# A two-layer interaction network: parts of w0 made behind chunk 0, and chunk 1 begun with a granule of layer 1

## Chip, core and metric

One core of one Trainium2 chip. The metric is the device time of one launch in microseconds, as the median of several runs. The engines are named as the profile names them: PE is TensorE, DVE is VectorE, ACT is ScalarE, POOL is GpSimd, SP is SyncE, which issues the DMAs here.

## The reference

512 samples have 32 fields of 32 numbers. Two layers multiply hidden rows with the fields, pair by pair, and contract the products with a weight; a third layer does so with one output. Each layer's output goes through a bias and relu, and part of it is summed over the 32 numbers as a result.

```python
h = x
for i, (W, b) in enumerate(zip(Ws, bs)):          # W0 (128, 32*32), W1 (128, 64*32), W2 (1, 64*32)
    O, H = W.shape[0], h.shape[1]
    z = jnp.einsum('bhd,bmd,ohm->bod', h, x, W.reshape(O, H, F))
    z = jax.nn.relu(z + b[None, :, None])
    if i < n_layers - 1:
        h, direct = z[:, :O // 2, :], z[:, O // 2:, :]
    else:
        direct = z
    directs.append(direct)
return jnp.sum(jnp.concatenate(directs, axis=1), axis=-1)
```

## The kernel before

The samples and their numbers form 16,384 columns, cut into 32 chunks of 512. A chunk needs 4 tiles of products and a short stacked tile for layer 0 and 16 tiles for layer 1, each 128 rows by 512 columns. They are made in granules of four tiles: in loop step i, granule 0 is layer 0 of chunk i+1, and granules 1 to 4 are layer 1 of chunk i. A granule is written here as i/j. Layer 0 of chunks 0 and 1 is done ahead of the loop, in `opening`.

A granule goes through the engines like this. DVE multiplies field tiles from SBUF with `h1` or, for layer 0, with the fields held in `shared`; both lie in PSUM (`multiply`, L405). One tile of granules 1 to 3 has its product in PSUM (`prod_d`, L413). Some of the tiles are split for a faster matmul: ACT makes `hi`, a rounded copy (L587, L595), POOL subtracts it to make `lo` (L577), and for the tile in PSUM DVE makes `lo_d` (L419). PE then does an unsplit tile in fp32 (L288) or a split one as three fp32r matmuls: `hi` with w_hi, `hi` with w_lo, `lo` with w_hi (L293, L294, L305; L298, L299, L301 for the tile in PSUM). `contract` puts them in this order: fp32 tiles, `hi`, `hi_d`, `lo_d`, and `lo` last.

The weights have parts of that kind too. `w0_hi` is made by one ACT instruction (L663), `w0_lo` by one POOL instruction (L563), and rows 32 to 63 of the last two tiles of `w0_hi`, which serve the stacked tile, are turned into a low part by one DVE instruction (L481). Both operands of L563 and L481 lie in SBUF, and so do both operands of the products of `opening` (L439). In the kernel before, these three instructions come ahead of chunk 0's work. They are first used by granule 1/0.

Each engine works through its own program in order, with semaphores between them; the order below is written out by hand. In loop step 1 DVE does granule 1/0 first, then 1/1, its tile in PSUM, 1/2, the stacked product (L449), `lo_d` of 1/1, the low part of the stack (L455), and on. For granule 1/0 the fields of chunk 2 must be in `shared`: ACT copies them there from the near tiles (`copy_fields`, L655), at the end of its work on chunk 0. Later ACT copies the first half of the pair (`copy_pair`, L601) to the same place. SP issues the opening's loads without a wait, then the second pair, two parts of `x_cols` and the identity once the first stacked product is made, and then the loop's loads: near tiles of chunk i+2 after granule i/1, the other tiles of chunk i+1 after granules i/2 to i/4. Dummy matmuls on zeros (`IDLE_PRODUCTS`, L324) fill waits of PE in the opening: 13 and 2 in that of chunk 0, 2 in that of chunk 1.

Of the kernel before, what the change touches and what calls it, by code (L numbers as in the profile page):

```python
# [5 lines left out]
F32 = mybir.dt.float32  # L6
F32R = mybir.dt.float32r
ALU = mybir.AluOpType
# [4 lines left out]
FIELDS = 32  # L13
# [12 lines left out]
GROUP = 4  # L26
# [29 lines left out]
IDLE_PRODUCTS = ((13, 0, 2, 0), (0, 2, 0, 0))  # L56
# [15 lines left out]
def granule(i, j):  # L72

    return 1 + GRANULES * i + j if i >= 0 else 0


def cin_kernel(nc, x_near, x_other, x_pair, x_cols, w0, w1, ident, out):
# [4 lines left out]

    def number(i, j):

        return granule(i, j) - (i == last)
# [6 lines left out]
    def splits_to(i, j):  # L92

        return sum(split(a, b) > 0 for a in range(i + 1) for b in range(a == last, GRANULES) if a < i or b <= j)

    with ExitStack() as ctx:
# [69 lines left out]
        w_hi_ready = sem("w_hi_ready")  # L166
# [43 lines left out]
        def _(sp):  # L210
# [41 lines left out]
            sp.wait_ge(stack_prod_ready, 1)  # L252
            load_pair(1, slice(0, STACKED))
            load_xt(0)
            load_xt(1)
            sp.dma_start(idents[:, :], ident).then_inc(final_loaded, 16)
            for i in range(chunks):
                if i + XN_RING <= last:
                    sp.wait_ge(prod_ready, number(i, 1) + 1)
                    if dve_split(i, 1):  # L260
                        sp.wait_ge(prod_d_ready, dve_number(i, 1))
                    load_near(i + XN_RING)
                for j in range(2, GRANULES):
                    if i < last:
                        sp.wait_ge(prod_ready, number(i, j) + 1)
                        if dve_split(i, j):
                            sp.wait_ge(prod_d_ready, dve_number(i, j))
                        load_other(i + 1, j)
                if i % 2 and (i + 3) // 2 < pairs:
                    sp.wait_ge(stack_prod_ready, (i + 3) // 2)  # L270
                    load_pair((i + 3) // 2, slice(0, STACKED))
                if i % 2 and 3 <= i and (i - 3) // 2 + 2 < pairs:
                    p = (i - 3) // 2
                    sp.wait_ge(v_ready, p + 1)
                    load_xt(p + 2)
# [5 lines left out]
        def _(pe):  # L281
# [75 lines left out]

            for i in range(chunks):
                if i == 0:

                    opening(1, u)
                elif i < last:

                    left = i + 1 if i > 1 else 1
                    pe.wait_ge(h1_ready, 2 * left)
                    pe.wait_ge(direct0_ready, left)
                    if i == 1:
                        pe.wait_ge(w0_lo_ready, 2)
                    layer0(i, acc0)
                    pe.wait_ge(stack_lo_ready, (i + 1) // 2)  # L370
                    pe.matmul(acc0[:, :], w0_hi[0:STACKED, GROUP + (i + 1) % 2, :], stack[:, :], start=False,  # L371
                              stop=True).then_inc(granule_done, 1)
                if i > 1:

                    pe.wait_ge(h2_ready, i - 1)
                    pe.wait_ge(direct1_ready, i - 1)
                for j in range(1, GRANULES):
# [22 lines left out]
        def _(dve):  # L400
# [63 lines left out]
            def use_u(p):  # L464
                dve.wait_ge(xt_loaded[p % 2], 16 * (p // 2 + 1))
                dve.wait_ge(u_ready, p + 1)
                if p:
# [11 lines left out]
            mid = slice(FIELDS, 2 * FIELDS)  # L479
            dve.wait_ge(w_hi_ready, 1)  # L480
            dve.tensor_tensor(w0_hi[mid, GROUP:, :], w0a[mid, GROUP:, :], w0_hi[mid, GROUP:, :].bitcast(F32),  # L481
                              ALU.subtract).then_inc(w0_lo_ready, 1)
# [23 lines left out]
            for i in range(chunks):  # L506
                if i % 2:
                    if 0 < i < last:
                        layer0(i)
                    layer1(i, 1)  # L510
                    layer1_d(i, 1)
                    layer1(i, 2)
# [48 lines left out]
        def _(pool):  # L561
            pool.wait_ge(w_hi_ready, 1)
            pool.tensor_tensor(w0_lo[:, :, :], w0a[:, 0:SPLIT[0], :], w0_hi[:, 0:SPLIT[0], :].bitcast(F32),  # L563
                               ALU.subtract).then_inc(w0_lo_ready, 1)
            for i in range(chunks):
                for j in range(i == last, GRANULES):
                    if i == 0 and j in (1, 3):
                        pool.wait_ge(w_hi_ready, 2 + j // 2)
                        for quarter in range(j - 1, j + 1):
                            some = slice(quarter * GROUP, (quarter + 1) * GROUP)  # L570
                            pool.tensor_tensor(w1_lo[:, some, :], w1s[:, some, :], w1_hi[:, some, :].bitcast(F32),
                                               ALU.subtract).then_inc(w1_lo_ready, 1)
# [8 lines left out]
        def _(act):  # L581
# [75 lines left out]
            def w1_hi_half(half):  # L657
                some = slice(half * T1 // 2, (half + 1) * T1 // 2)
                act.wait_ge(w1_loaded[half], 16)
                act.activation(w1_hi[:, some, :], w1s[:, some, :], ACT.Copy).then_inc(w_hi_ready, 1)  # L660

            act.wait_ge(w0_summed, 2)
            act.activation(w0_hi[:, :, :], w0a[:, :, :], ACT.Copy).then_inc(w_hi_ready, 1)  # L663
            leave_hidden0(0)
            for i in range(chunks):
                if i == 0:
# [7 lines left out]
                    make_hi(0, 4)  # L674
                    copy_fields(2)
                elif i % 2:
# [114 lines left out]
```

## Time and profile before

| | us |
|---|---|
| runs, median of 3 | 513.45 |
| lowest, highest | 511.74, 513.73 |
| profiled execution, its own time | 512.46 |
| its span, first to last instruction | 510.7 |
| PE busy, share of the span | 499.7, 98% |
| POOL busy | 480.3, 94% |
| DVE busy | 477.2, 93% |
| ACT busy | 396.1, 78% |
| DMA, share of 16 engines | 81.5% |

The profile is of one execution. Busy time is a sum over the whole span; what an engine waits for in a stretch is read from waits, windows and timelines. In a timeline, times count from the span's start, a number behind x joins instructions of a kind, and the bracket tells how long the engine was idle ahead and what ended that. A matmul's end is modelled, so one that follows another may be shown overlapping it.

### The profile page before, as it was taken

What the parts mean: (1) busy time and instruction counts of PE and PEld (TensorE: products, weight loads), DVE (VectorE), ACT (ScalarE), POOL (GpSimd) and SP (SyncE); (2) the same over time, 40 slices, a digit from 0 to 9 for tenths busy, and PEclk for the clock granted to TensorE, in tenths of its full rate; (3) what the DMA queues carried; (4) which work ended last, traced back from release to release, by engine and by line L of the source; (5) the groups of instructions that cost most, each with busy time, mean ns of one, the idle gap of its engine ahead of it and who ended that gap; (6) DMA issues with size and microseconds to landing.
All of it is one profiled execution on the core that took longest, in us unless ns stands there. A gap on an engine that the chain in (4) does not pass through costs nothing.

```text
span 510.7 us, 6050 instructions
## 1 busy us (share of the span) xinstructions
PE 499.7 (98%) x1986; PEld 361.5 (71%) x1986; DVE 477.2 (93%) x440; ACT 396.1 (78%) x477; POOL 480.3 (94%) x167
## 2 busy tenths in 40 slices
PE   7989999999999999999999999999999999999996
PEld 5446767777777777777777777777777777777774
DVE  4879999999999999999999999999999999999882
ACT  1658887969879697887969788796987879788761
POOL 0678999999999999999999999999999999999992
PEclk9999999999999999999999999999999999999998
DMA  8998888888897878898898889978888888987600
GB/s 311 394 408 292 340 321 321 290 314 332 289 355 266 315 298 307 326 343 322 282 323 296 296 343 335 322 277 325 316 289 349 311 312 304 308 332 276 244 4 21
DMA packets 23646, 153.32 MB, mean 300 GB/s; under 512 B 2688, under 2 KB 4864, under 8 KB 7488
## 3 DMA queue, kind: packets, MB, share of 16 engines
q1 hardware_dynamic: 23616, 152.94, 81.5%
q8 instruction: 16, 0.26, 0.2%
q14 instruction: 14, 0.11, 0.1%
HBM read 152.67 MB, written 0.26 MB: 299 GB/s over the span
## 4 chain that ended last, share of the span: by engine, by line
PE 89%; DVE 4%; DMA 4%; issue 1%; ACT 1%; POOL 1%; SPq 0%; DVEq 0%
PE acc L288 20%; PE acc L305 17%; PE acc L293 17%; PE acc L294 17%; PE acc L299 4%; PE acc L298 4%; PE acc L301 4%; PE u L342 3%; DVE prod L405 3%; DMA xo<-in_x_other 2%; DMA xn<-in_x_near 1%; PE acc L371 1%; POOL lo L577 1%; PE acc L331 0%; ACT hi L587 0%
## 5 line engine op out<-in xcount | busy, mean ns | idle before, releaser
L577 POOL TENSOR_TENSOR lo<-prod,hi 128x1536 fp32r<-128x1536 f32 (+2 forms) x158 | 474.2, 3078 | 6.0 <-ACT hi L587 5.7
L587 ACT ACTIVATE hi<-prod 128x1536 fp32r<-128x1536 f32 (+2 forms) x158 | 205.8, 1303 | 38.2 <-DVE prod L405 37.3
L293 PE MATMUL acc<-hi,w_hi 128*128 128x512 f32 x407 | 211.1, 519 | 0.3 <-ACT hi L587 0.3
L405 DVE TENSOR_TENSOR prod<-xo,h 128x1536 f32<-128x1536 f32 (+1 forms) x96 | 186.1, 1938 | 2.7 <-DMA xo<-in_x_other 1.4
L294 PE MATMUL acc<-hi,w_lo 128*128 128x512 f32 x407 | 159.7, 392 | 0.0
L305 PE MATMUL acc<-lo,w_hi 128*128 128x512 f32 x407 | 119.4, 393 | 2.3 <-POOL lo L577 2.3
L293 PEld LDWEIGHTS acc<-hi,w_hi 128*128 128x128 f32 x407 | 76.4, 188 | 43.9 <-issue 26.7
L294 PEld LDWEIGHTS acc<-hi,w_lo 128*128 128x128 f32 x407 | 76.6, 188 | 42.1 <-issue 30.3
L288 PE MATMUL acc<-prod,w1s 128*128 128x512 f32 x204 | 104.2, 596 | 0.0
L305 PEld LDWEIGHTS acc<-lo,w_hi 128*128 128x128 f32 x407 | 76.1, 188 | 20.7 <-POOL lo L577 3.9
L405 DVE TENSOR_TENSOR prod<-xn,shared 128x2048 f32<-128x2048 f32 x30 | 68.3, 2278 | 3.8 <-ACT shared L655 3.8
L419 DVE TENSOR_TENSOR lo_d<-prod_d,hi_d 128x512 fp32r<-128x512 f32 x93 | 63.6, 684 | 1.1 <-ACT hi_d L595 1.0
L595 ACT ACTIVATE hi_d<-prod_d 128x512 fp32r<-128x512 f32 x93 | 55.3, 595 | 5.1 <-DVE prod_d L413 3.8
L405 DVE TENSOR_TENSOR prod<-xn,h 128x1536 f32<-128x1536 f32 (+1 forms) x32 | 56.5, 1764 | 1.4 <-PE acc L305 1.1
L413 DVE TENSOR_TENSOR prod_d<-xo,h 128x512 f32<-128x512 f32 x62 | 43.2, 696 | 5.7 <-DVE lo_d L419 0.5
L620 ACT ACTIVATE h<-acc,w_small 64x512 f32<-64x512 f32 x62 | 40.0, 645 | 8.0 <-PE acc L333 4.8
L288 PEld LDWEIGHTS acc<-prod,w1s 128*128 128x128 f32 x204 | 37.3, 189 | 9.9 <-issue 3.2
L655 ACT ACTIVATE shared<-xn 128x512 f32<-128x512 f32 x30 | 18.0, 601 | 33.1 <-DMA xn<-in_x_near 32.0
L299 PE MATMUL acc<-hi_d,w_lo 128*128 128x512 f32 x93 | 36.4, 392 | 0.0
L298 PE MATMUL acc<-hi_d,w_hi 128*128 128x512 f32 x93 | 36.3, 390 | 0.0
L301 PE MATMUL acc<-lo_d,w_hi 128*128 128x512 f32 x93 | 36.2, 389 | 0.0
L288 PE MATMUL acc<-prod,w_small 128*128 128x512 f32 x60 | 30.8, 594 | 0.6 <-issue 0.5
(54 smaller groups left out, 324.0 us busy)
## 6 DMA issues: line engine op xcount, KB each, us to landing
xo<-in_x_other SPq DMA_DIRECT2D x96, 1024.0 KB, 5.2
xn<-in_x_near SPq DMA_DIRECT2D x30, 1280.0 KB, 5.5
xp<-in_x_pair SPq DMA_DIRECT2D x15, 384.0 KB, 7.8
xt<-in_x_cols SPq DMA_DIRECT2D x16, 128.0 KB, 7.7
xn<-in_x_near SPq DMA_DIRECT2D x2, 768.0 KB, 6.7
xn<-in_x_near SPq DMA_DIRECT2D x2, 512.0 KB, 7.2
w1s<-in_w SPq DMA_DIRECT2D x2, 512.0 KB, 11.2
w_small<-in_w SPq DMA_DIRECT2D x1, 547.5 KB, 5.5
```

Source lines behind the costliest of these rows:

```text
L288: mm = pe.matmul(acc[:, :], w[t], prod[:, place(j), t, :], start=closes[0] and t == parts, stop=closes[1] and not parts and t == GROUP - 1)
L293: pe.matmul(acc[:, :], w_hi[t], hi[j][:, t, :], start=False, stop=False)
L294: pe.matmul(acc[:, :], w_lo[t], hi[j][:, t, :], start=False, stop=False)
L298: pe.matmul(acc[:, :], w_hi[whole], hi_d[:, at, :], start=False, stop=False)
L299: pe.matmul(acc[:, :], w_lo[whole], hi_d[:, at, :], start=False, stop=False)
L301: pe.matmul(acc[:, :], w_hi[whole], lo_d[:, at, :], start=False, stop=False)
L305: mm = pe.matmul(acc[:, :], w_hi[t], lo[j][:, t, :], start=False, stop=closes[1] and t == parts - 1)
L405: dve.tensor_tensor(prod[:, place(j), 0:whole, :], fields[:, 0:whole, :], by.unsqueeze(1).broadcast_to([P, whole, CHUNK]), ALU.mult).then_ ...
L419: dve.tensor_tensor(lo_d[:, dve_place(j), :], prod_d[:, :], hi_d[:, dve_place(j), :].bitcast(F32), ALU.subtract).then_inc(lo_d_ready, 1)
L577: pool.tensor_tensor(lo[j][:, some, :], prod[:, place(j), some, :], hi[j][:, some, :].bitcast(F32), ALU.subtract).then_inc(lo_ready, 1)
L587: act.activation(hi[j][:, some, :], prod[:, place(j), some, :], ACT.Copy).then_inc(hi_ready, 1)
L595: act.activation(hi_d[:, dve_place(j), :], prod_d[:, :], ACT.Copy).then_inc(hi_d_ready, 1)
```

## The change

The order of granules becomes a function: (1, 0, 2, 3, 4) in loop step 1, as before in all others. Numbers of granules, on which the semaphores count, follow it. The three instructions that make w0's parts move: ACT's to the end of its work on chunk 0, POOL's to the start of loop step 1, DVE's behind granule 1/0 in loop step 1. The semaphore `w_hi_ready` becomes two. In loop step 1 ACT does `hi` and `hi_d` of 1/1, then the copy of the fields, then `hi` of 1/0, the copy of the pair and the stack's high part at once. SP issues the second pair behind the near tiles of chunk 2, and `x_cols` and the identity at the end of its step 1. The two dummy products in the opening of chunk 1 go.

```diff
-IDLE_PRODUCTS = ((13, 0, 2, 0), (0, 2, 0, 0))
+IDLE_PRODUCTS = ((13, 0, 2, 0), (0, 0, 0, 0))
...
+    def order(i):
+        return (1, 0, 2, 3, 4) if i == 1 else tuple(range(i == last, GRANULES))
...
     def number(i, j):
-        return granule(i, j) - (i == last)
+        return 1 + GRANULES * i + order(i).index(j) if i >= 0 else 0
...
@@ sync
-            sp.wait_ge(stack_prod_ready, 1)
-            load_pair(1, slice(0, STACKED))
-            load_xt(0)
-            load_xt(1)
-            sp.dma_start(idents[:, :], ident).then_inc(final_loaded, 16)
             for i in range(chunks):
...
                     load_near(i + XN_RING)
+                if i == 0:
+                    sp.wait_ge(stack_prod_ready, 1)
+                    load_pair(1, slice(0, STACKED))
                 for j in range(2, GRANULES):
...
+                if i == 1:
+                    load_xt(0)
+                    load_xt(1)
+                    sp.dma_start(idents[:, :], ident).then_inc(final_loaded, 16)
...
@@ tensor
+            opening(1, u)
             for i in range(chunks):
-                if i == 0:
-                    opening(1, u)
-                elif i < last:
...
+                for j in order(i):
+                    if j == 0:
+                        if i:
+                            layer0_next(i)
+                        continue
...
@@ vector
             dve.tensor_tensor(first_stack[:, :], xp[0:FIELDS, 0, :], xp[0:FIELDS, 1, :],
                               ALU.mult).then_inc(stack_prod_ready, 1)
-            mid = slice(FIELDS, 2 * FIELDS)
-            dve.wait_ge(w_hi_ready, 1)
-            dve.tensor_tensor(w0_hi[mid, GROUP:, :], w0a[mid, GROUP:, :], w0_hi[mid, GROUP:, :].bitcast(F32),
-                              ALU.subtract).then_inc(w0_lo_ready, 1)
             opening(1)
...
                 if i % 2:
-                    if 0 < i < last:
+                    if 1 < i < last:
                         layer0(i)
                     layer1(i, 1)
                     layer1_d(i, 1)
+                    if i == 1:
+                        layer0(i)
+                        mid = slice(FIELDS, 2 * FIELDS)
+                        dve.wait_ge(w0_hi_ready, 1)
+                        dve.tensor_tensor(w0_hi[mid, GROUP:, :], w0a[mid, GROUP:, :], w0_hi[mid, GROUP:, :].bitcast(F32),
+                                          ALU.subtract).then_inc(w0_lo_ready, 1)
                     layer1(i, 2)
...
@@ gpsimd
-            pool.wait_ge(w_hi_ready, 1)
-            pool.tensor_tensor(w0_lo[:, :, :], w0a[:, 0:SPLIT[0], :], w0_hi[:, 0:SPLIT[0], :].bitcast(F32),
-                               ALU.subtract).then_inc(w0_lo_ready, 1)
             for i in range(chunks):
-                for j in range(i == last, GRANULES):
+                if i == 1:
+                    pool.wait_ge(w0_hi_ready, 1)
+                    pool.tensor_tensor(w0_lo[:, :, :], w0a[:, 0:SPLIT[0], :], w0_hi[:, 0:SPLIT[0], :].bitcast(F32),
+                                       ALU.subtract).then_inc(w0_lo_ready, 1)
+                for j in order(i):
...
@@ scalar
-            act.wait_ge(w0_summed, 2)
-            act.activation(w0_hi[:, :, :], w0a[:, :, :], ACT.Copy).then_inc(w_hi_ready, 1)
+            act.wait_ge(w0_loaded[1], 16)
             leave_hidden0(0)
...
                     make_hi(0, 4)
+                    act.wait_ge(w0_summed, 2)
+                    act.activation(w0_hi[:, :, :], w0a[:, :, :], ACT.Copy).then_inc(w0_hi_ready, 1)
+                elif i == 1:
+                    make_hi(i, 1)
+                    make_hi_d(i, 1)
                     copy_fields(2)
+                    make_hi(i, 0)
+                    copy_pair(1)
+                    make_stack_hi(1)
+                    leave_direct0(i)
+                    make_hi(i, 2)
+                    make_hi_d(i, 2)
...
```

## Rows read from the trace of the kernel before

**Rows 1.** TensorE's waits, whole run: who, for whom, us in total, times, longest.

```profile
PE acc L305 <- POOL lo L577: 2.3, 2, 1.9
PE acc L331 <- DVE prod L439: 1.2, 1, 1.2
```

**Rows 2.** Windows of 20 us: length, busy us (instructions) per engine, PEclk, DMA share, GB/s.

```profile
140.00:160.00 20.00, 19.89 (x83) 14.47 (x82) 18.91 (x18) 16.23 (x21) 19.86 (x7) 1.00 0.82 303
```

**Rows 3.** The chain that ended last, by time: start us, us, what.

```profile
45.01 2.28 DVE prod L405
...
47.31 1.50 ACT hi L587
...
48.88 3.52 POOL lo L577
...
52.44 0.97 PE acc L305 x3
```

**Rows 4.** Timeline of DVE: start us, us, instruction, count, idle ahead and its cause.

```profile
5.18 1.29 DVE L439 TENSOR_TENSOR prod<-xn 128x512 f32<-128x512 f32 x2 [4.18 <-DMA xn<-in_x_near]
...
8.96 2.02 DVE L439 TENSOR_TENSOR prod<-xn 128x512 f32<-128x512 f32 x2 [1.08 <-DMA xn<-in_x_near]
...
11.60 0.41 DVE L481 TENSOR_TENSOR w_hi<-w_small,w_hi 32x256 fp32r<-32x256 f32 x1
...
14.92 2.29 DVE L405 TENSOR_TENSOR prod<-xn,h 128x2048 f32<-128x2048 f32 x1 [0.34 <-ACT h L620]
...
23.05 2.29 DVE L405 TENSOR_TENSOR prod<-xo,h 128x2048 f32<-128x2048 f32 x1 [0.48 <-DMA xo<-in_x_other]
29.09 2.29 DVE L405 TENSOR_TENSOR prod<-xn,shared 128x2048 f32<-128x2048 f32 x1 [3.76 <-ACT shared L655]
31.30 1.75 DVE L405 TENSOR_TENSOR prod<-xn,h 128x1536 f32<-128x1536 f32 x1
32.96 0.69 DVE L413 TENSOR_TENSOR prod_d<-xn,h 128x512 f32<-128x512 f32 x1
33.56 1.75 DVE L405 TENSOR_TENSOR prod<-xo,h 128x1536 f32<-128x1536 f32 x1
```

**Rows 5.** Timeline of ACT, 4 to 50 us.

```profile
7.91 0.84 ACT L663 ACTIVATE w_hi<-w_small 128x768 fp32r<-128x768 f32 x1 [5.89 <-DVE w_small L430]
...
25.37 1.06 ACT L587 ACTIVATE hi<-prod 128x1024 fp32r<-128x1024 f32 x1 [0.36 <-DVE prod L405]
28.40 0.60 ACT L655 ACTIVATE shared<-xn 128x512 f32<-128x512 f32 x1 [1.98 <-DMA xn<-in_x_near]
...
41.02 1.04 ACT L587 ACTIVATE hi<-prod 128x1024 fp32r<-128x1024 f32 x1
41.96 0.58 ACT L595 ACTIVATE hi_d<-prod_d 128x512 fp32r<-128x512 f32 x1
```

**Rows 6.** Timeline of POOL, 0 to 120 us.

```profile
8.83 0.99 POOL L563 TENSOR_TENSOR w_lo<-w_small,w_hi 128x384 fp32r<-128x384 f32 x1 [8.39 <-ACT w_hi L663]
...
20.57 2.39 POOL L577 TENSOR_TENSOR lo<-prod,hi 128x1024 fp32r<-128x1024 f32 x1 [0.89 <-ACT hi L587]
22.90 2.54 POOL L571 TENSOR_TENSOR w_lo<-w1s,w_hi 128x512 fp32r<-128x512 f32 x2
25.39 4.71 POOL L577 TENSOR_TENSOR lo<-prod,hi 128x1024 fp32r<-128x1024 f32 x2
32.98 8.20 POOL L577 TENSOR_TENSOR lo<-prod,hi 128x1536 fp32r<-128x1536 f32 x3 [2.88 <-ACT hi L587]
```

**Rows 7.** Windows of chosen stretches; the last number is what DMA moved in GB/s.

```profile
25.00:30.00 5.00, 5.00 (x16) 2.59 (x15) 1.24 (x2) 1.66 (x3) 5.00 (x3) 1.00 1.02 425
...
48.00:52.00 4.00, 4.00 (x15) 2.36 (x13) 3.90 (x5) 3.22 (x4) 3.87 (x2) 1.00 0.74 197
```

**Rows 8.** Timeline of TensorE's matmuls, 0 to 55 us.

```profile
14.41 0.61 PE L324 MATMUL prod_d<-v 128*128 128x128 f32 x4
...
36.51 0.96 PE L305 MATMUL acc<-lo,w_hi 128*128 128x512 f32 x3 [1.90 <-POOL lo L577]
```

More of the change, by code:

```diff
@@ L69, in dve_place @@
     return DVE_GRANULES.index(j)
-def granule(i, j):
-    return 1 + GRANULES * i + j if i >= 0 else 0
 def cin_kernel(nc, x_near, x_other, x_pair, x_cols, w0, w1, ident, out):
@@ L92, in splits_to @@
     def splits_to(i, j):
-        return sum(split(a, b) > 0 for a in range(i + 1) for b in range(a == last, GRANULES) if a < i or b <= j)
+        return sum(split(a, b) > 0 for a in range(i + 1) for b in order(a) if a < i or number(i, b) <= number(i, j))
     with ExitStack() as ctx:
@@ L165, in cin_kernel @@
         w0_summed = sem("w0_summed")
-        w_hi_ready = sem("w_hi_ready")
+        w0_hi_ready = sem("w0_hi_ready")
+        w1_hi_ready = sem("w1_hi_ready")
         w0_lo_ready = sem("w0_lo_ready")
@@ L356, in _, with layer0_next @@
             opening(0, acc0)
-            for i in range(chunks):
-                if i == 0:
-                    opening(1, u)
-                elif i < last:
[L364 to L377, printed above, removed]
+            def layer0_next(i):
+                left = i + 1 if i > 1 else 1
+                pe.wait_ge(h1_ready, 2 * left)
+                pe.wait_ge(direct0_ready, left)
+                if i == 1:
+                    pe.wait_ge(w0_lo_ready, 2)
+                layer0(i, acc0)
+                pe.wait_ge(stack_lo_ready, (i + 1) // 2)
+                pe.matmul(acc0[:, :], w0_hi[0:STACKED, GROUP + (i + 1) % 2, :], stack[:, :], start=False,
+                          stop=True).then_inc(granule_done, 1)
+            opening(1, u)
+            for i in range(chunks):
+                for j in order(i):
[3 more added lines that the diff above has]
+                        continue
+                    if j == 1 and i > 1:
+                        pe.wait_ge(h2_ready, i - 1)
+                        pe.wait_ge(direct1_ready, i - 1)
                     if i == 0 and j in (1, 3):
@@ L561, in _ @@
         def _(pool):
-            pool.wait_ge(w_hi_ready, 1)
-            pool.tensor_tensor(w0_lo[:, :, :], w0a[:, 0:SPLIT[0], :], w0_hi[:, 0:SPLIT[0], :].bitcast(F32),
-                               ALU.subtract).then_inc(w0_lo_ready, 1)
             for i in range(chunks):
-                for j in range(i == last, GRANULES):
+                if i == 1:
+                    pool.wait_ge(w0_hi_ready, 1)
+                    pool.tensor_tensor(w0_lo[:, :, :], w0a[:, 0:SPLIT[0], :], w0_hi[:, 0:SPLIT[0], :].bitcast(F32),
+                                       ALU.subtract).then_inc(w0_lo_ready, 1)
+                for j in order(i):
                     if i == 0 and j in (1, 3):
-                        pool.wait_ge(w_hi_ready, 2 + j // 2)
+                        pool.wait_ge(w1_hi_ready, 1 + j // 2)
                         for quarter in range(j - 1, j + 1):
@@ L659, in w1_hi_half @@
                 act.wait_ge(w1_loaded[half], 16)
-                act.activation(w1_hi[:, some, :], w1s[:, some, :], ACT.Copy).then_inc(w_hi_ready, 1)
-            act.wait_ge(w0_summed, 2)
-            act.activation(w0_hi[:, :, :], w0a[:, :, :], ACT.Copy).then_inc(w_hi_ready, 1)
+                act.activation(w1_hi[:, some, :], w1s[:, some, :], ACT.Copy).then_inc(w1_hi_ready, 1)
+            act.wait_ge(w0_loaded[1], 16)
             leave_hidden0(0)
@@ L674, in _ @@
                     make_hi(0, 4)
-                    copy_fields(2)
+                    act.wait_ge(w0_summed, 2)
[3 more added lines that the diff above has]
+                    make_hi_d(i, 1)
+                    copy_fields(2)
+                    make_hi(i, 0)
[4 more added lines that the diff above has]
+                    make_hi_d(i, 2)
+                    if i + 2 <= last:
+                        copy_fields(i + 2)
+                    make_hi(i, 3)
+                    make_hi_d(i, 3)
+                    if i < last:
+                        leave_hidden0(i + 1)
+                    make_hi(i, 4)
                 elif i % 2:
```

## Prediction

> **What bounds the kernel now.** I read the waits of TensorE first, then its windows, then the chain, then the first 60 us engine by engine. Over the whole run TensorE waits for semaphores for only a few microseconds, the largest sum being 2.3 us for POOL's `lo` tiles [rows 1]. From 80 to 480 us it is practically full: one of twenty windows of 20 us stands for all, the least of them has 19.89 us [rows 2]. In those windows POOL and DVE are nearly full too, but TensorE, which waits for neither there, sets the pace. So a change that touches only the first chunks can win or lose only what TensorE idles before it settles, and whoever is last at that point decides. The chain of waits names it: the product of layer 0 for chunk 3 (granule 2/0) on DVE (45.01), its `hi` copy on ACT (47.31), its `lo` on POOL (48.88), and at 52.44 the matmuls that need it [rows 3]. After that no large wait for POOL follows. **The time is therefore moved by as much as the DVE instruction at 45.01 is moved**, as long as TensorE has some slack there, and the question is what DVE does between 23 and 45 us.
>
> DVE has one large hole: 3.76 us before 29.09, where the product of layer 0 for chunk 2 (granule 1/0) waits for ACT's copy of the shared fields (L655); ACT starts that at 28.40, when the near tiles of chunk 2 have landed [rows 4, 5]. Its rows behind that, up to 45.01, have no idle put down to a wait; three of them stand here [rows 4].
>
> **Part 1, the opening.** The POOL instruction on w0 (8.83, 0.99 us) leaves this place [rows 6]. The two DVE products that start at 8.96 beside it take 2.02 us together, a like pair at 5.18 took 1.29 us [rows 4]: 0.73 us more, and the one difference I see is POOL at work while DVE multiplies two tiles that both lie in SBUF. Without it the last products of chunk 0 are 0.73 us earlier, TensorE's wait for them (1.2 us, [rows 1]) shrinks by that, and so does `h1` for chunk 0. DVE gets less: it was idle for just 0.34 us ahead of 14.92 [rows 4], its products of chunk 1 ahead of that need loads whose landing I leave where it is, and starts 0.34 to 0.42 us earlier (0.08 us is the usual overlap of two DVE instructions). I take 0.42; the upper end is 0.73. The two removed dummy products (four matmuls, 0.61 us from first start to last end, 0.45 us of the queue) come off TensorE [rows 8]. The DVE instruction on w0 (0.41 us) and ACT's (0.84 us) leave the opening as well [rows 4, 5]; ACT's lay in a wait and is worth nothing there, DVE's lay ahead of a load. ACT's new wait for the second w0 load stands ahead of `h1`, which comes far later: nothing.
>
> Chunk 0's last two products wait for loads that do not move; the last one stays at 23.05 [rows 4]. Taking 0.7 MB of other loads out of the queue could bring it up to 0.3 us earlier; an estimate, since it waited 0.48 us for its load. POOL, on the other hand, runs from 20.57 without a pause through `lo` of granule 0/2, two parts of w1, and `lo` of 0/3 and 0/4, up to 25.39 + 4.71 = 30.10 [rows 6]; this row of work starts 0.42 us earlier because the product of granule 0/2 does, and ends at 29.68. TensorE waits for `lo` there, so of its 1.2 us gain (0.73 + 0.45) about 0.4 us is left when it enters chunk 1.
>
> **Part 2, the loads.** `x_pair` (384 KB), two `x_cols` (256 KB) and the identity (64 KB) stood ahead of the near tiles of chunk 2; now only the near tiles and then the pair follow chunk 0's loads. 0.72 MB at 425 GB/s [rows 7] is 1.7 us: the near tiles land at about 26.7 instead of 28.4. The pair lands some 1 us later, at about 27.7; it is needed by `copy_pair` at 33. What stands behind the moved loads now is the pair of chunks 4 and 5 and the near tiles of chunk 4. They are 0.33 MB, 0.8 us at 425 GB/s; from 48 to 52 us DMA moved only 197 GB/s [rows 7], so they find room and I cost them at nothing; without that cover ACT's copy for chunk 4 would be up to 0.8 us late. SP issues the three where it waits for products anyway.
>
> **Part 3, chunk 1 with granule 1 first.** DVE, by start-to-start spacings: the product of granule 0/4 starts at 23.05; granule 1/1 follows 2.21 us later (31.30 - 29.09) at 25.26, its PSUM part 1.66 us later (32.96 - 31.30) at 26.92, ending at 27.61 [rows 4]. Now the copy of the fields: ACT does `hi` of 0/4 from 25.37 to 26.43, then the moved w0 instruction (0.84 us) to 27.18, then `hi` of 1/1 from 27.10, `hi_d` 0.94 us later (41.96 - 41.02), the copy when that is about done, 0.5 us later, 28.55 to 29.15 [rows 5]. By then the near tiles have been there for 2 us. **The copy is late for a new reason: ACT's queue, no longer the load.** The layer-0 product starts at 29.24, after an idle of 1.6 us in place of 3.76, but one granule of layer 1 is already behind it. Next is the moved DVE instruction on w0 at 29.24 + 2.21 = 31.45. Alone it costs 0.33 us (0.41 less the overlap), and granule 1/2 would start at 31.78 instead of 33.56: 1.8 us gained, 2.1 with the 0.3 us from the load.
>
> **It is not alone.** POOL: 29.68, then the moved w0 part (0.99), then `lo` of 1/1, two tiles of 2.4 us as at 20.57, from 30.52 to 32.92 [rows 6]. The DVE instruction has both operands in SBUF, as those at 8.96 had. There the first product ended at 10.38 (2.02 less 0.60 for the second, the spacing of two), 0.56 us after POOL's end at 9.82; less its own 0.69 it began in effect at 9.69, when POOL was all but done [rows 4, 6]. All other DVE instructions of chunk 1 have an operand in PSUM, and with POOL busy throughout they keep their length. So I let the instruction wait until 32.78 and end at 33.19; granule 1/2 starts at 33.11 instead of 33.56. **The gain is 0.45 us.** It is fixed by POOL's end, so the 0.3 us from the load would not add to it. The bounds of this stretch are 0 (gain 1.8 to 2.1) and one more POOL instruction (below); a plain 0.73 us as measured gives 1.05.
>
> The Trainium skill, "SBUF — State Buffer", section "Who interferes with whom", says that a DVE instruction with two SBUF inputs contends with a GpSimd instruction that reads SBUF, and that the one issued later is blocked for the whole of the other. By that rule the wait is the rest of POOL's 2.4 us and not a constant 0.73 us, and the sum would be 0.45 and not 1.05 us; the stretched pair at 8.96 agrees with it, one case only. It speaks against moving this instruction to where POOL never rests.
>
> **TensorE** does 1/1 first, entering at about 31.1. It is through with all that needs neither POOL nor `lo_d` at 33.3, and then waits for `lo_d` of 1/1, which DVE makes only after 1/2 and the stack product, near 36.1. The wait of 1.90 us at 36.51 [rows 8] is replaced by one of 2.8 us. Nothing but TensorE's own products stands behind it, and it leaves granules 1/1 and 0 about 0.5 us earlier than before. By the same count it still has nearly 1 us of slack when the `lo` of granule 2/0 comes [rows 3]. The other steps of DVE, ACT and POOL from 33.56 on are the same, so 45.01 moves to 44.56 and 52.44 to 52.0.
>
> **The sum** is minus 0.45 us on the profiled 512.46 us (span 510.7): 512.0. The runs shown have a median of 513.45 and go from 511.74 to 513.73, so the profiled one lies 1.0 below; I take the middle, 512.95, as the base: **512.5 us**.
>
> **Rivals.** (a) *No collision*: the moved DVE instruction runs its 0.41 us. For it: one measured case of stretching only, and this instruction has 32 partitions. Against: the same operands in SBUF, POOL at work. Gain 1.8 to 2.1: 511.0 us. (b) *A second turn for POOL*, the case that ends slower: if POOL's next `lo` (granule 1/0, three tiles, the first of the 8.20 us at 32.98: about 3.5) is ready the moment the two-tile one ends, POOL may go first again. It becomes ready 3.89 us after the layer-0 product starts (32.98 - 29.09), at 33.13, 0.2 us after 32.92; were that product 0.3 us earlier, it would be ready in time. Price 3.5: 0.45 becomes minus 3.05, 516.0 us. (c) *Nothing moves*: ACT's queue is slower than reckoned, or the loads behind the moved ones come late after all (up to 0.8 us): 513 us, inside the forecast's own range.
>
> **How the numbers follow.** Forecast 0.50; (c), its neighbour, 0.18; (a) 0.20; (b) 0.07; 0.05 for something I don't see. The range of the forecast and (c) is 511.5 to 513.9 (runs differ by 1 us either way). The range for 8 in 10 takes in (a) and leaves out (b): 510.6 to 514.2. Half a per cent, 2.57 us, is about what can be told from no change here. Only (a) together with luck in the runs passes it below: 0.07. (b) passes it above, with a little of the rest: 0.08. Same: 0.85.
>
> **What would show it.** The DVE instruction on w0 in chunk 1 lasting about 1.7 us instead of 0.41, ending some 0.3 us after a POOL instruction; DVE idle near 1.6 us ahead of the layer-0 product, put down to ACT; the near tiles landing before the copy; the two products of the opening down to 1.3 us; TensorE waiting near 36 us for `lo_d`; the `hi`, `lo` chain of granule 2/0 about 0.45 us earlier. Wrong would be a short w0 instruction, a length of 5 us, or a new TensorE wait after 53 us.

## The result, and the profile after

The changed kernel takes 510.25 us (median of 20 runs, 509.68 to 512.26), the kernel before beside it 512.49 (20 runs, 511.48 to 513.73). The ratio is 0.996, with an interval of 0.9952 to 0.9968: 2.24 us less, clear of the noise, within half a per cent, and 0.35 us below the lower end of the range. The profiled execution took 510.65 us (span 508.8), 1.81 less than that of before.

The timeline of DVE in the changed kernel, beside [rows 4]:

```profile
9.02 1.29 DVE L444 TENSOR_TENSOR prod<-xn 128x512 f32<-128x512 f32 x2 [1.13 <-DMA xn<-in_x_near]
...
15.60 2.29 DVE L410 TENSOR_TENSOR prod<-xn,h 128x2048 f32<-128x2048 f32 x1 [0.85 <-ACT h L629]
...
22.91 2.29 DVE L410 TENSOR_TENSOR prod<-xo,h 128x2048 f32<-128x2048 f32 x1 [0.18 <-DMA xo<-in_x_other]
...
29.25 2.29 DVE L410 TENSOR_TENSOR prod<-xn,shared 128x2048 f32<-128x2048 f32 x1 [1.68 <-issue]
31.57 0.47 DVE L517 TENSOR_TENSOR w_hi<-w_small,w_hi 32x256 fp32r<-32x256 f32 x1
32.08 1.75 DVE L410 TENSOR_TENSOR prod<-xo,h 128x1536 f32<-128x1536 f32 x1
...
42.16 0.69 DVE L424 TENSOR_TENSOR lo_d<-prod_d,hi_d 128x512 fp32r<-128x512 f32 x1 [0.27 <-ACT hi_d L604]
...
43.89 2.27 DVE L410 TENSOR_TENSOR prod<-xn,shared 128x2048 f32<-128x2048 f32 x1
```

The two opening products last 1.29 us together, as foreseen. The one of granule 0/1 is later than before (15.60 for 14.92) and waits for ACT. Layer 0 of chunk 2 starts at 29.25 (the bracket says issue; ACT's copy, below, ends at 29.16), and the w0 instruction behind it (31.57) lasts 0.47 us: **the collision with POOL's `lo` on which the forecast rested did not come**. Granule 1/2 starts 1.48 us earlier; 0.36 of that is lost again at 42.16, and the product that the forecast named as the bound stands at 43.89, 1.12 earlier.

The timelines of ACT and of POOL, beside [rows 5, 6]:

```profile
12.95 1.28 ACT L629 ACT_TABLE_LOAD   x1 [12.95 <-PE acc L334]
14.24 1.33 ACT L629 ACTIVATE h<-acc,w_small 64x512 f32<-64x512 f32 x2
...
27.96 0.58 ACT L604 ACTIVATE hi_d<-prod_d 128x512 fp32r<-128x512 f32 x1
28.56 0.60 ACT L664 ACTIVATE shared<-xn 128x512 f32<-128x512 f32 x1
...
40.06 0.60 ACT L664 ACTIVATE shared<-xn 128x512 f32<-128x512 f32 x1 [2.58 <-DMA xn<-in_x_near]
```

```profile
21.26 2.38 POOL L586 TENSOR_TENSOR lo<-prod,hi 128x1024 fp32r<-128x1024 f32 x1 [0.89 <-ACT hi L596]
...
26.07 4.73 POOL L586 TENSOR_TENSOR lo<-prod,hi 128x1024 fp32r<-128x1024 f32 x2
30.73 1.04 POOL L573 TENSOR_TENSOR w_lo<-w_small,w_hi 128x384 fp32r<-128x384 f32 x1
31.70 8.41 POOL L586 TENSOR_TENSOR lo<-prod,hi 128x1024 fp32r<-128x1024 f32 x3
```

ACT's first instruction is a load of its function table. It stands behind the wait for TensorE's first layer-0 sum, on the way to `h1`; that is why DVE waits at 15.60. POOL's row of work therefore starts at 21.26 and its `lo` of 1/1 at 31.70, 0.13 us after DVE has issued the w0 instruction. The copy of the fields at 28.56 follows ACT's own queue. The copy for chunk 3 at 40.06 waits 2.58 us for its load, and DVE's idle at 42.16 comes from ACT being held up there.

TensorE's waits in the whole run, beside [rows 1], the row that takes the place of its wait near 36 us [rows 8], two windows beside [rows 2, 7], and the chain beside [rows 3]:

```profile
PE acc L306 <- POOL lo L586: 2.0, 3, 1.0
...
PE acc L302 <- DVE lo_d L424: 0.5, 1, 0.5
PE acc L332 <- DVE prod L444: 0.4, 1, 0.4
```

```profile
35.08 0.50 PE L302 MATMUL acc<-lo_d,w_hi 128*128 128x512 f32 x1 [0.47 <-DVE lo_d L424]
```

```profile
25.00:30.00 5.00, 4.35 (x13) 2.29 (x14) 3.31 (x4) 4.08 (x6) 5.00 (x3) 1.00 1.04 345
140.00:160.00 20.00, 20.00 (x83) 14.76 (x82) 19.41 (x19) 16.66 (x21) 20.00 (x8) 1.00 0.86 319
```

```profile
44.82 3.48 POOL lo L586
48.33 3.52 POOL lo L586
51.89 0.98 PE acc L306 x3
```

The wait near 36 us is 0.47 us, not the 2.8 foreseen, and that for the opening's products fell from 1.2 to 0.4. From 25 to 30 us DMA moves 345 GB/s in place of 425, with the moved loads gone; from 140 to 160 us TensorE is full as before. The matmuls that the chain ends on are at 51.89 for 52.44, only 0.55 us earlier: POOL's `lo` tiles now follow each other from 44.82 on, and POOL is last there instead of DVE. The first group of layer 2 on TensorE moves by the same 0.56 us (62.09 to 61.53), the second by DVE's 1.12 (93.14 to 92.02). Between the two lies one more wait of TensorE: layer 0 of chunk 4 begins when ACT has copied the `direct` half of chunk 3 out of the accumulator. ACT, then TensorE, in the kernel before and in the changed one:

```profile
65.83 0.69 ACT L626 ACTIVATE direct<-acc,w_small 64x512 f32<-64x512 f32 x1
...
66.62 1.10 PE L288 MATMUL acc<-prod,w_small 128*128 128x512 f32 x2 [0.53 <-issue]
```

```profile
64.71 0.69 ACT L635 ACTIVATE direct<-acc,w_small 64x512 f32<-64x512 f32 x1
...
65.50 1.10 PE L289 MATMUL acc<-prod,w_small 128*128 128x512 f32 x2
```

Both times TensorE begins 0.10 us after that copy ends, and so it does in every profile of this document but that of e14. On ACT the copy stands behind the high part of the stack, which needs DVE's stacked product of that step (64.49 before, 63.37 now), and it moves with that, by 1.12 us. This is where TensorE takes over DVE's shift.

Two more pieces make up the span's 1.9 us, and neither is traced to the change. Between 154 and 184 us the shift grows by 0.4; against the same profile of before, the kernel before itself wins 0.4 there in a later execution (e12). The last 0.3 us lie behind TensorE's last group of layer 2, at 504 us.

### The profile page after: what moved, and what is told of

The parts are those of the page before. It is cut to its first block, busy times and chain, and to the rows that moved or that the text cites. A ratio compares the mean times of both kernels' runs of the same rounds, so it can differ in the third digit from the quotient of the medians.

```text
span 508.8 us, 6043 instructions
## 1 busy us (share of the span) xinstructions
PE 499.6 (98%) x1982; PEld 362.2 (71%) x1982; DVE 477.1 (94%) x440; ACT 395.8 (78%) x477; POOL 480.0 (94%) x167
## 4 chain that ended last, share of the span: by engine, by line
PE 89%; DMA 6%; ACT 1%; POOL 1%; SPq 1%; DVE 1%; issue 0%; DVEq 0%; ACTq 0%
PE acc L289 20%; PE acc L306 18%; PE acc L294 18%; PE acc L295 17%; PE acc L300 4%; PE acc L299 4%; PE acc L302 4%; DMA xo<-in_x_other 3%; PE u L343 3%; DMA xn<-in_x_near 2%; POOL lo L586 1%; PE acc L368 1%; ACT hi L596 1%; DVE prod L410 0%; SPq L228 0%
```

## The experiments

The table sets beside each other, for each profiled execution, where DVE starts the product of granule 2/0, how far that is from 45.01, how far TensorE's second group of layer 2 is from 93.14, and the median of the runs. The kernel before, run beside them, had medians of 512.16 (e1 to e4), 512.54 (e5, e6, e8), 511.97 (e9 to e11) and 512.31 (e13, e14); the ratios below are against these runs.

| kernel | 2/0 at | shift of DVE | shift of TensorE | median us |
|---|---|---|---|---|
| e9, before with the pair moved | 45.07 | +0.06 | +0.13 | 511.31 |
| e10, before with x_cols, identity moved | 44.26 | -0.75 | -0.69 | 511.25 |
| e4, before with all loads moved | 44.46 | -0.55 | -0.50 | 510.41 |
| e11, e4 with POOL's w0 part later | 43.52 | -1.49 | -1.43 | 510.22 |
| changed kernel | 43.89 | -1.12 | -1.12 | 510.25 |
| e5, changed with x_cols, identity back | 43.90 | -1.11 | -1.12 | 510.71 |
| e6, changed with the pair back | 46.53 | +1.52 | +1.57 | 513.05 |
| e3, changed with all loads back | 44.02 | -0.99 | -1.00 | 512.77 |
| e1, changed, table load first | 44.79 | -0.22 | -0.21 | 512.18 |
| e2, changed, w0 instruction later | 44.32 | -0.69 | -0.69 | 511.21 |
| e14, changed with 0.33 us more on DVE | 46.01 | +1.00 | +2.17 | 512.11 |
| e8, changed order, w0 in the opening | 42.82 | -2.19 | -1.69 | 509.92 |
| e13, e8 with all loads back | 42.85 | -2.16 | -2.11 | 510.89 |

TensorE follows DVE's product to 0.07 us in eleven of the thirteen; e14 (the clock, below) and e8 are the others. Of four further profiles, e7 and e16 agree too, e15 is off by 0.5 us and e12 by 1.7 (below). In e8, e12 and e15 ACT's `direct` copy, and TensorE 0.10 us behind it, came later than the product of granule 2/0 would have it: it ended at 64.83, 68.13 and 65.48. The profile is one execution, and not always a typical one: 510.87 us in e3, 511.42 in e1 and 509.55 in e13 are the lowest of ten runs each, 511.42 in e4 the highest of six.

### Where the collision went

**e1, the table load first.** ACT begins with a copy of one column.

```diff
+            act.wait_ge(zeros_ready, 1)
+            act.activation(direct[0:P, 0:1], v[:, 0:1], ACT.Copy)
             act.wait_ge(w0_loaded[1], 16)
```

> The changed kernel with ACT's table load back at the program's start, by a copy of one column of zeros as ACT's first instruction. Collision theory (a DVE instruction with both operands in SBUF waits for the POOL instruction under way): h1 for chunk 0 is 1.3 us earlier, POOL's lo of granule 1/1 runs from about 30.5 to 32.9 us, DVE's w0 instruction is issued at about 31.4 inside it and lasts 1.6 to 1.9 us instead of 0.47; granule 1/2 starts at about 33.1 instead of 32.1; time 510.5 to 511.3 us, no faster than the changed kernel's 510.25. Rival, no collision: the w0 instruction keeps 0.41 to 0.47 us, granule 1/2 starts at 31.8 to 32.1, time 509.7 to 510.3 us.

512.18 us, ratio 0.9995 (0.9983 to 1.0006). DVE, then POOL, then windows:

```profile
14.51 2.28 DVE L410 TENSOR_TENSOR prod<-xn,h 128x2048 f32<-128x2048 f32 x1
...
29.10 2.29 DVE L410 TENSOR_TENSOR prod<-xn,shared 128x2048 f32<-128x2048 f32 x1 [1.69 <-issue]
31.41 1.89 DVE L517 TENSOR_TENSOR w_hi<-w_small,w_hi 32x256 fp32r<-32x256 f32 x1
33.34 1.75 DVE L410 TENSOR_TENSOR prod<-xo,h 128x1536 f32<-128x1536 f32 x1
```

```profile
29.64 1.04 POOL L573 TENSOR_TENSOR w_lo<-w_small,w_hi 128x384 fp32r<-128x384 f32 x1
30.61 6.01 POOL L586 TENSOR_TENSOR lo<-prod,hi 128x1024 fp32r<-128x1024 f32 x2
```

```profile
33.00:36.00 3.00, 0.51 (x3) 0.08 (x1) 2.97 (x4) 0.66 (x2) 3.00 (x2) 1.00 1.05 441
36.00:39.40 3.40, 3.06 (x6) 1.82 (x6) 3.27 (x4) 2.66 (x4) 1.83 (x2) 0.50 0.61 187
```

With the load out of the way the product of granule 0/1 starts at 14.51, 0.41 us earlier than in the kernel before, and POOL begins `lo` of 1/1 at 30.61, as the forecast had it (30.52). The w0 instruction meets it and lasts 1.89 us; granule 1/2 starts at 33.34, and TensorE waits 2.8 us for `lo_d`, until 36.34, again as forecast. From 36.02, shortly before that wait ends, to 39.43 its granted clock is at half, the 1.2 GHz level; the engine had been mostly idle (0.51 us busy from 33 to 36).

**e2, the w0 instruction behind granule 1/2.**

```diff
+                    layer1(i, 2)
+                    if i == 1:
                         mid = slice(FIELDS, 2 * FIELDS)
...
-                    layer1(i, 2)
```

> The changed kernel with DVE's w0 instruction moved behind granule 1/2, where it is issued at about 33.4 us while POOL is inside lo of 1/1 (31.7 to 34.3 in the changed kernel). Collision theory: it lasts about 1.2 us (up to 34.2 and then its own 0.41), the stacked product starts at about 34.5 instead of 33.75, time 0.3 to 0.9 us over the changed kernel: 510.6 to 511.1. Rival, no collision: 0.41 to 0.47 us long, time as the changed kernel's, 510.25.

511.21 us, ratio 0.9979 (0.9969 to 0.9989): at 33.18 it lasts 1.22 us. It ends 0.29 after POOL's `lo` (31.73, and 2.38 long).

**e14, a third of a microsecond more ahead of it.**

```diff
+        spare = sb("spare", [P, 2 * P])
...
+                        dve.wait_ge(w1_loaded[0], 16)
+                        dve.tensor_tensor(spare[:, :], w1s[:, 0:2, :].rearrange("p t o -> p (t o)"),
+                                          h1[:, 1, 0:2 * P], ALU.mult)
                         mid = slice(FIELDS, 2 * FIELDS)
```

> The changed kernel with one more VectorE product of 256 columns, one operand in PSUM, 0.33 us on the queue, ahead of the w0 instruction; its result is not used. Theory of the edge: the w0 instruction comes at 31.9, after GpSimd has begun its next lo at 31.7, lasts 2.2 us or more instead of 0.47, granule 1/2 starts near 34.2 instead of 32.08, and the time is 512.0 to 512.8 us. Rival (no edge, a delay costs what it lasts): 510.3 to 510.7.

512.11 us, ratio 0.9991 (0.9972 to 1.0011). The ten runs fall into two groups: five from 510.66 to 511.26, five from 512.96 to 513.91. The profiled one (513.91) is of the second. DVE, then POOL, then a window:

```profile
31.50 0.41 DVE L517 TENSOR_TENSOR spare<-w1s,h 128x256 f32<-128x256 f32 x1
31.93 2.59 DVE L521 TENSOR_TENSOR w_hi<-w_small,w_hi 32x256 fp32r<-32x256 f32 x1
34.55 1.75 DVE L411 TENSOR_TENSOR prod<-xo,h 128x1536 f32<-128x1536 f32 x1
```

```profile
31.86 5.96 POOL L590 TENSOR_TENSOR lo<-prod,hi 128x1024 fp32r<-128x1024 f32 x2
```

```profile
36.90:43.80 6.90, 6.25 (x13) 4.29 (x14) 6.66 (x8) 5.19 (x7) 5.16 (x3) 0.51 0.64 208
```

DVE issues 0.07 us after POOL here, and the instruction lasts 2.59 us. TensorE waits 2.8 us, and its clock is at half for 6.8 us from 36.93. **So there is an edge**, a moment at which a small delay turns the order of the two instructions round: 0.33 us of added work cost 0.2 us or 3.1 us (the groups' medians of 510.90 and 513.75, against 510.68 for the changed kernel beside it in e15). Of the 3.1, 2.1 are DVE's (46.01 for 43.89); TensorE is another 1.2 behind, which fits the clock. That the first group is the other order of issue is concluded; no run of it was profiled.

### What the moved loads do

**e3 and e7, all loads back**, the rest of the change left in.

```diff
+            sp.wait_ge(stack_prod_ready, 1)
+            load_pair(1, slice(0, STACKED))
+            load_xt(0)
+            load_xt(1)
+            sp.dma_start(idents[:, :], ident).then_inc(final_loaded, 16)
             for i in range(chunks):
...
-                    sp.wait_ge(stack_prod_ready, 1)
-                    load_pair(1, slice(0, STACKED))
...
-                    load_xt(0)
-                    load_xt(1)
-                    sp.dma_start(idents[:, :], ident).then_inc(final_loaded, 16)
```

> The changed kernel with the pair, the x_cols and the identity loaded where the kernel before has them. Theory that the order of granules made the gain: the near tiles of chunk 2 land at about 28.4 us, the copy of the fields still starts at 28.5 to 28.7 because of ACT's queue, time within 0.5 us of the changed kernel's 510.25. Rival, the loads made the gain: the copy starts after 29 us or DVE waits for other tiles, time 511.5 to 512.5 us.

> A second look at the changed kernel with the loads back, whose first profile was its fastest execution (510.87 us against a median of 512.77). Theory of late loads: in a typical execution the near tiles of chunk 2 land at 29 us or later, or those of chunk 3 at 41 or later, and the layer-0 products of chunks 2 and 3 wait for ACT's copies 1 to 2 us longer. Rival, the TensorE clock: loads land as before (28.2, 40.1), and the granted clock falls to half in a stretch of the opening after a wait of TensorE.

512.77 us, ratio 1.0003 (0.9989 to 1.0018): without the moved loads the change is worth nothing. The two profiled executions took 510.87 (e3) and 510.44 us (e7), far below that median, and don't show why: in the first DVE issues the w0 instruction at 31.61, POOL at 31.69.

**e4, the loads alone**, the reverse edit made in the kernel before.

> The kernel before with only the loads moved as in the change. Theory: the copy of the fields waited for the near tiles alone there, so it starts at about 26.5 us, the layer-0 product for chunk 2 at about 27.2 instead of 29.1, and DVE keeps 1 to 1.9 us of it: 510.5 to 511.5 us. Rival, without the new order the gain is lost again (near tiles of chunk 3 and ACT's copy of them late as before): 512 to 512.5 us.

510.41 us, ratio 0.9956 (0.994 to 0.9971): the intervals don't tell the loads alone from the whole change.

**e5 and e6, one part of the loads back** in the changed kernel: in e5 the three `x_cols` and identity lines, in e6 the pair's.

> The changed kernel with only the x_cols and the identity (320 KB in rows of 1 KB and 0.5 KB) loaded where the kernel before has them; the pair stays behind the near tiles. Theory that these short-row loads ahead of the near tiles are what costs: time 511.5 to 512.8 us, near that of all loads back (512.77). Rival, that the pair (384 KB in 4 KB rows) or the sum of bytes costs: 510.2 to 511.2 us.

> The changed kernel with only the pair loaded where the kernel before has it; the x_cols and the identity stay behind. Theory that the short-row loads cost: time as the changed kernel's, 510.0 to 510.7 us. Rival, that the pair or the bytes cost: 511 to 512.8 us.

e5: 510.71 us, ratio 0.9973 (0.9956 to 0.999). e6: 513.05, ratio 1.0009 (0.9996 to 1.0023). DVE and POOL in e6:

```profile
24.25 2.29 DVE L409 TENSOR_TENSOR prod<-xo,h 128x2048 f32<-128x2048 f32 x1 [1.28 <-DMA xo<-in_x_other]
...
32.83 2.21 DVE L516 TENSOR_TENSOR w_hi<-w_small,w_hi 32x256 fp32r<-32x256 f32 x1
```

```profile
32.36 5.98 POOL L585 TENSOR_TENSOR lo<-prod,hi 128x1024 fp32r<-128x1024 f32 x2
```

Chunk 0's last load lands at 24.17 instead of 22.83, DVE comes to the w0 instruction 0.47 us after POOL has begun, and that lasts 2.21 us. The pair shares the queue with that load, but that it delays it is not shown by this profile alone: in the six others with the pair in its old place (before, e3, e7, e10, e12, e13) the load lands between 22.39 and 23.17, as it does with the pair moved (22.25 to 23.23). What the runs show is that the pair's place costs 2.3 us beside e5 (513.05 to 510.71).

**e9 and e10, one part of the loads moved** in the kernel before: in e9 the pair, in e10 `x_cols` and the identity.

> The kernel before, with one thing moved: the second pair (384 KB) is issued behind the near tiles of chunk 2, while the two parts of x_cols and the identity stay at their old place. Theory (the pair is what delays chunk 0's last tile and the near tiles of chunk 2): 510.2 to 511.0 us, the near tiles landing at about 27.7. Rival (it is the sum of all that was moved, or x_cols and identity): 511.5 to 512.6.

> The kernel before, with the other part moved: the two parts of x_cols and the identity are issued at the end of SP's step 1, the pair stays at its old place ahead of the near tiles of chunk 2. Theory (the pair is the cause): no gain, 512.0 to 512.6 us, the near tiles landing near 28. Rival (x_cols and identity, 320 KB, matter as much): 510.5 to 511.3 us.

e9: 511.31 us, ratio 0.9986 (0.9977 to 0.9996). e10: 511.25, ratio 0.9989 (0.9976 to 1.0003). That it was all the pair's doing fell here: in the old order each half moved brings near tiles forward. Those of chunk 2 land at 28.38 with everything ahead of them, at 27.60 (e9) and 27.63 (e10) with half, at 26.36 with none (e11); in e4, also with none, fifteen of the sixteen parts are there at 26.62 and the last at 27.83. ACT and DVE in e9:

```profile
27.62 0.60 ACT L657 ACTIVATE shared<-xn 128x512 f32<-128x512 f32 x1 [1.11 <-DMA xn<-in_x_near]
...
41.24 0.60 ACT L657 ACTIVATE shared<-xn 128x512 f32<-128x512 f32 x1 [3.06 <-DMA xn<-in_x_near]
```

```profile
43.34 0.69 DVE L421 TENSOR_TENSOR lo_d<-prod_d,hi_d 128x512 fp32r<-128x512 f32 x1 [0.75 <-ACT hi_d L597]
...
45.07 2.27 DVE L407 TENSOR_TENSOR prod<-xn,shared 128x2048 f32<-128x2048 f32 x1
```

In e9 the next near tiles come late too (41.24), ACT is held up by them, `hi_d` with it, and DVE's gain of 0.77 us is gone at 45.07.

### The order without the edge

**e8 and e16, the new order with w0's parts in the opening**, where they meet no one: ACT's first, DVE's ahead of the second chunk's opening, POOL's when those products are done. The copy for chunk 3 comes behind `hi_d` of 1/3.

```diff
+            mid = slice(FIELDS, 2 * FIELDS)
+            dve.wait_ge(w0_hi_ready, 1)
+            dve.tensor_tensor(w0_hi[mid, GROUP:, :], w0a[mid, GROUP:, :], w0_hi[mid, GROUP:, :].bitcast(F32),
+                              ALU.subtract).then_inc(w0_lo_ready, 1)
             opening(1)
...
+            pool.wait_ge(prod_ready, 2)
+            pool.wait_ge(w0_hi_ready, 1)
+            pool.tensor_tensor(w0_lo[:, :, :], w0a[:, 0:SPLIT[0], :], w0_hi[:, 0:SPLIT[0], :].bitcast(F32),
+                               ALU.subtract).then_inc(w0_lo_ready, 1)
...
-            act.wait_ge(w0_loaded[1], 16)
+            act.wait_ge(w0_summed, 2)
+            act.activation(w0_hi[:, :, :], w0a[:, :, :], ACT.Copy).then_inc(w0_hi_ready, 1)
...
-                    if i + 2 <= last:
-                        copy_fields(i + 2)
...
+                    copy_fields(3)
```

> The changed kernel with w0's parts kept in the opening where nothing collides (ACT's copy first on ACT, so the table load is early; DVE's part ahead of chunk 1's opening products; POOL's part after the last of these), and ACT's copy of the fields of chunk 4 (third near tiles) behind hi_d of granule 1/3. Theory of collision and ACT's queue: the layer-0 product for chunk 2 starts at about 28.3 us instead of 29.25, granule 1/2 at 30.6 instead of 32.1, the product of granule 2/0 at 42.3 to 43 instead of 43.9; 508.5 to 509.7 us. Rival, that loads set the pace up to 40 us (near tiles of chunk 3 land at 40 whatever the engines do): 510 to 510.5 us, as the changed kernel.

> The kernel of e8 once more, beside e13 and the changed kernel: 509.9 us, 0.3 below the changed kernel. Rival: the same as the changed kernel within 0.2.

509.92 us (ratio 0.995, 0.9934 to 0.9965) and 510.23 (0.9951, 0.9934 to 0.9968); the changed kernel beside the second, **e15**, took 510.68 (0.9962, 0.9948 to 0.9976). It is 0.3 to 0.45 us below the changed kernel, which the intervals don't tell apart.

> The changed kernel as it is, beside e14: 510.25 us as before. If its slower executions (two of twenty at 512.2) come from the same edge and one of them is profiled, the w0 instruction lasts about 2 us in it.

The profiled one took 510.83; an execution near 512.2 was not profiled. In this one DVE issues the w0 instruction at 31.26, inside POOL's part of w0 (30.74 to 31.79); it lasts 0.81 us and ends at 32.07, as in the first profile (32.04).

**e13, e8 with all loads back** (the edit of e3):

> The changed order with w0's parts kept in the opening and the copy for chunk 3 later (as in e8, 509.92 us), but with the second pair, x_cols and the identity at their old place. There is no VectorE instruction with two SBUF operands left in chunk 1. Theory of the edge: the loads cost no more than what they delay chunk 0's last tile, 0.1 to 1.3 us; a median of 510.0 to 511.0. Rival (the loads cost the changed order 2.3 to 2.8 us for another reason, as in e3 and e6): 512.2 to 512.8.

510.89 us, ratio 0.9972 (0.9959 to 0.9984). DVE:

```profile
22.49 2.29 DVE L408 TENSOR_TENSOR prod<-xo,h 128x2048 f32<-128x2048 f32 x1 [0.37 <-DMA xo<-in_x_other]
...
28.73 2.29 DVE L408 TENSOR_TENSOR prod<-xn,shared 128x2048 f32<-128x2048 f32 x1 [1.69 <-DMA xn<-in_x_near]
...
42.85 2.27 DVE L408 TENSOR_TENSOR prod<-xn,shared 128x2048 f32<-128x2048 f32 x1
```

The last load is waited for 0.37 us, layer 0 of chunk 2 still starts at 28.73, and no product stands behind POOL. With the edge gone the loads are worth 0.7 to 1.0 us by the medians (510.89 to 510.23 and 509.92), not 2.5. Where a typical run of e13 loses that is not shown, as its profile is of the lowest of ten.

**e11, the loads moved and POOL's part of w0 later**, in the kernel before (e4 with `pool.wait_ge(prod_ready, 2)` ahead of L563).

> The kernel before with the loads moved (which alone measured 510.41 us) and POOL's part of w0 held back until chunk 0's opening products are done. Expected: the two products near 9 us fall from 1.6 to 2.0 us together to 1.3 us. If the end of the opening waits for loads, the time is as without that, 510.2 to 510.6 us; rival: the 0.7 us from the collision reach the end, 509.7 us.

510.22 us, ratio 0.9964 (0.9953 to 0.9976), as e4. DVE:

```profile
9.15 1.29 DVE L441 TENSOR_TENSOR prod<-xn 128x512 f32<-128x512 f32 x2 [1.31 <-DMA xn<-in_x_near]
...
27.07 2.29 DVE L407 TENSOR_TENSOR prod<-xn,shared 128x2048 f32<-128x2048 f32 x1 [1.89 <-ACT shared L658]
```

The two products are down to 1.29 us, but nothing of that reaches the end: chunk 0's last products wait for loads (the last lands at 22.81), and so does the copy ahead of 27.07.

**e12, the kernel before once more.**

> The kernel before, once more, for a second look at its trace. If the second pair disturbs the loads ahead of it by an amount that differs from execution to execution, the wait of VectorE for chunk 0's last tiles (0.48 us ahead of 23.05 in the first look) and the landing of the near tiles of chunk 2 (28.4) lie elsewhere here by half a microsecond or more, and the time with them. Rival: they stand within 0.2 us of the first look.

513.21 us for one run. DVE, then ACT:

```profile
23.00 2.29 DVE L405 TENSOR_TENSOR prod<-xo,h 128x2048 f32<-128x2048 f32 x1 [0.46 <-DMA xo<-in_x_other]
29.09 2.29 DVE L405 TENSOR_TENSOR prod<-xn,shared 128x2048 f32<-128x2048 f32 x1 [3.80 <-ACT shared L655]
```

```profile
57.10 0.60 ACT L655 ACTIVATE shared<-xn 128x512 f32<-128x512 f32 x1 [3.87 <-DMA xn<-in_x_near]
```

The opening is the first profile's to 0.1 us up to 47 us: the rival holds. Yet TensorE's second group is 1.66 us later. The near tiles of chunk 4 came late, the copy is at 57.10 instead of 55.11. So these two runs of the kernel before differ by something else than the second pair.

## Why the prediction was right or wrong

**What bounds the time: the right instruction, by another path.** The DVE product at 45.01 set the shift of TensorE near 93 us, to 0.07 us in all but two kernels of the table. It did not do so by POOL's `lo` and the matmuls at 52.44, which moved by 0.55 us only, but by DVE's later steps and ACT's `direct` copy ahead of 66.62. The 0.7 us that the profile gains behind that are traced to nothing in the change: e12, the kernel before, has 0.4 of them too.

**The opening: the step that failed.** "ACT's new wait for the second w0 load stands ahead of `h1`, which comes far later: nothing." ACT's instruction on w0 had been its first, and the load of the function table stood with it at the start of the kernel before, where ACT had nothing to do:

```profile
0.73 1.28 ACT L663 ACT_TABLE_LOAD   x1 [0.73 <-PEq L784]
7.91 0.84 ACT L663 ACTIVATE w_hi<-w_small 128x768 fp32r<-128x768 f32 x1 [5.89 <-DVE w_small L430]
```

With that instruction gone the load comes with `h1`, at 12.95, and costs 1.28 us there. The Trainium skill, "ScalarE: Activation LUTs", section "What ACT_TABLE_LOAD costs", has about 1283 ns for it; the trace agrees. The product of granule 0/1 came 0.68 us later instead of 0.42 earlier, and with it POOL's whole row. e1 undoes only this: there the product came 0.41 earlier, the collision came, and of the gain nothing is left that the runs tell from none (ratio 0.9995; DVE's product at 44.79, 0.22 us earlier for the 0.45 forecast).

**The collision: mechanism and price right, its moment wrong, by the step above.** The prediction put POOL's `lo` of 1/1 at "30.52 to 32.92" and DVE's instruction at 31.45. Measured were 31.70 and 31.57, so DVE came first, by 0.13 us. Where it came second (e1, e6, e14, e2) it ended 0.31, 0.30, 0.28 and 0.29 us after POOL's instruction, taking that as 2.38 us long; "some 0.3 us" was forecast. In the changed kernel it ends 0.27 after POOL's w0 part (30.73 + 1.04). That the later of the two is blocked for the whole of the other is what the Trainium skill says in "SBUF — State Buffer", section "Who interferes with whom"; these runs agree. Rival (b), a second turn for POOL, came in none of these, though in e1, e6 and e14 POOL's next `lo` was ready in time: its `hi` ended at 32.91, 34.32 and 33.10, the `lo` under way at 33.03, 34.76 and 34.24.

So the time is rival (a)'s: 1.8 to 2.1 us by the prediction, 1.81 by the profiles, 2.24 by the medians. Its 511.0 is too high for the base: 512.95 was taken, the larger sample of before has 512.49. That the number fits is luck, for its grounds did not hold. The same instruction with its 32 partitions is stretched in e1, e6 and e14; it was only not in POOL's way here. Granule 1/2 starts at 32.08 and not 31.78, 0.36 us go at 42.16, so that DVE's product gains 1.12; the rest, 0.7 us of the profiles and 1.1 of the medians, no step of the prediction has, and its cause stays open.

**The loads: landing right, worth wrong.** Forecast were 26.7 for the near tiles and 27.7 for the pair, measured 26.39 and 28.11. The copy, said to be late for ACT's queue and due at 28.55, stood at 28.56, the product at 29.25 for 29.24. From this it followed rightly that near tiles are not what the loads are worth in the new order. But "the last product stays at 23.05", with at most 0.3 us to win, left out that this load can also land later with the pair in its old place, as in e6 by 1.3 us; with the edge 0.13 us away that decides the collision. That the pair is the cause in e6, and that e3's runs of 512.5 to 513.6 are such collisions, is concluded from e6, e13 and e14 and not shown; none of those runs of e3 was profiled.

**How the parts add up, by the medians.** Loads alone: 1.8 us (e4; 2.3 by its ratio). Order alone, with w0's parts where e8 has them: 1.4 us (e13). Both: 2.1 to 2.6 us (e16, e8), less than the sum, which fits that both shorten the same hole ahead of layer 0 of chunk 2. The change as made reaches 2.24; order and w0 parts without the loads bring nothing (e3), which fits the edge eating the 1.4.

**TensorE's wait** of 2.8 us came in e1, e6 and e14, not in the changed kernel (0.47). The clock fell to half shortly before its end in e1 and e14 and not in e6; that was not foreseen, and by 93 us it shows in e14 (1.2 us) and not in e1.

## What to carry to other kernels

When an instruction is moved off the head of an engine's program, ask what was tied to its being first; here a table load of 1.28 us. When the forecast of a collision rests on two engines' times being 0.1 to 0.9 us apart, write down the margin and everything that could use it up, loads included, and give neither outcome much more than the other. A mechanism whose price is right and whose moment is off by a microsecond predicts the wrong case.

## What the runs showed of the hardware that was not expected

The order of issue decides between DVE and POOL to within 0.1 us: 0.08 us ahead (e3) the w0 instruction lasts 0.41 us, 0.07 us behind (e14) 2.59. Where DVE is first, POOL pays a little: its `lo` lasts 2.60 us in e3 and 2.62 in the changed kernel, 2.38 in e14.

In these profiles a load is as late as the last of its sixteen parts. In e12 fifteen parts of one load for chunk 2 had landed by 45.95 and the last at 49.64, and the loads behind it kept some of that delay; in the changed kernel the near tiles of chunk 3 had fifteen parts at 38.39 and the last at 39.96, and ACT's copy began at 40.06. In both kernels a fetch of 16 KB of instructions starts on one of the DMA engines at 31 to 33 us, and in all profiles but that of e4 one part of the near tiles of chunk 3 is late by 0.6 to 1.6 us (0.3 in e4). That the fetch causes it was not tried.
